# Slots of a mixture of experts found pair by pair in the attention loop, rows scattered instead of gathered, two copies on another engine

## What was changed

The slots are computed for two batches at a time inside the loop (`places` on TensorE, `place` on VectorE), eight batches behind, so `LAG` is 28. GpSimd scatters the rows of each pair, four indirect transfers of 128 rows a pair, to their slots in a DRAM array `xs_d`; each row carries its destination code as a 129th column, and the array is filled beforehand with a background from a constant (2.6 MB, one transfer issued by the SyncE queue ahead of the first expert weights). The tiles of slots then come by plain transfers issued by SyncE, and `dest` is read from the 129th column. The search by 0/1 matrices and the gathers are gone. The copies of `oT` and `xcT` out of PSUM in the loop are made by ScalarE where VectorE made them; the second choice of an expert stands later in the loop; the weights of the two experts are computed after the last turn.

```diff
+LAG = 28
+XROWS = E * STRIDE + 2 * TOK
...
-            for u in range(2):
-                sp.wait_ge(s["c_xcopy"], (u + 1) * B // 2 + 2)
-                half = slice(u * B // 2, (u + 1) * B // 2)
-                sp.dma_start(xn2_d.rearrange("(p n) d -> p n d", p=128)[:, half, :], xn[:, half, :]).then_inc(s["st_xn2"], 16)
+            def tile(t, j):
+                g = t * GT + j
+                sp.dma_start(xg[:, j, :], xs_d[bass.ds(g * 128, 128), :]).then_inc(ld_xg[j], 16)
+
+            sp.wait_ge(s["st_xs"], 16 * 2 * B)
+            for j in range(GT):
+                tile(0, j)
...
+                        for j in range(NEED[u + 1] if 0 < u < GE - 1 else 0 if u == 0 else GT, NEED[u + 2] if u < GE - 2 else GT):
+                            sp.wait_ge(s["dest_ready"], t * GT + j + 1)
+                            tile(t + 1, j)
...
+            pool.tensor_copy(xr[:, n, 0:D], xn[:, n, 0:D]).then_inc(s["c_xcopy"], 1)
+
+        def scatter_rows(pool, n):
+            pool.wait_ge(s["c_place"], n + 2)
+            for m in (n, n + 1):
+                for k, rows in ((0, xn), (1, xr)):
+                    pool.indirect_dma_start(xs_d, bass.IndirectOffsetOnAxis(ap=qi[:, k, m:m + 1], axis=0), rows[:, m, :],
+                                            None).then_inc(s["st_xs"], 16)
...
+        def place(dve, n):
+
+            two = slice(n, n + 2)
+            links = [n // 2 * 5]
+
+            def link(ins):
+                ins.then_inc(s["c_pos"], 1)
+                links[0] = links[0] + 1
+                dve.wait_ge(s["c_pos"], links[0])
+
+            dve.wait_ge(s["c_posps"], n // 2 + 1)
+            before_them = bank[0][:, 0:2 * E].rearrange("p (o b e) -> p o b e", o=1, e=E).broadcast_to([128, 2, 2, E])
+            link(dve.tensor_tensor(r1[:], oh[:, :, two, :], before_them, ALU.mult))
+            link(dve.tensor_reduce(pos[:, :, two], r1[:], AX.X, ALU.add))
+            link(dve.tensor_tensor(q1[:, :, two], pos[:, :, two], code[:, :, two], ALU.subtract))
+            link(dve.scalar_tensor_tensor(q1[:, :, two], left[:, :, two], -float(STRIDE), q1[:, :, two], ALU.mult, ALU.add))
+            link(dve.scalar_tensor_tensor(q1[:, :, two], pos[:, :, two], float(CAP), q1[:, :, two], ALU.is_lt, ALU.mult))
+            dve.scalar_tensor_tensor(qi[:, :, two], code[:, :, two], float(E * STRIDE), q1[:, :, two], ALU.add,
+                                     ALU.add).then_inc(s["c_place"], 2)
+
+        def places(pe, n):
+            pe.wait_ge(s["c_csum"], n + 2)
+            wait(pe, s["c_pos"], n // 2 * 5)
+            pe.matmul(bank[0][:, 0:2 * E], before_b[:], cnt[:, n:n + 2, :].rearrange("p b e -> p (b e)"), start=True, stop=False)
+            pe.matmul(bank[0][:, 0:2 * E], ones_b[:], csum[:, n:n + 2, :].rearrange("p b e -> p (b e)"), start=False,
+                      stop=True).then_inc(s["c_posps"], 1)
...
+                if u == 0 and there(b - 8, B):
+                    for n in (b - 8, b - 7):
+                        add_counts(pool, n)
...
-                if u == 1 and there(b - 7, B):
-                    for n in (b - 7, b - 6):
-                        add_counts(pool, n)
+                if u == 1 and there(b - 9, B):
+                    if b == 9:
+                        pool.wait_ge(s["st_bg"], 16)
+                    scatter_rows(pool, b - 9)
...
-            for g in range(AHEAD):
-                gather(g)
             for g in range(NMAP):
-                if g + AHEAD < NMAP:
-                    gather(g + AHEAD)
                 scatter(g)
...
+                if hg == 1 and there(b - 2, B):
+                    act.wait_ge(s["c_oT"], b - 1)
+                    act.activation(oT[:], bank[7][:, 0:T], ACT.Copy).then_inc(s["c_oTsb"], 1)
+                if hg == 1 and there(b - 4, B):
+                    act.wait_ge(s["c_xcT"], b - 3)
+                    act.activation(xcT[u][:], bank[1][:, XCT0:XCT0 + T], ACT.Copy).then_inc(s["c_xcsb"], 1)
...
-                if hg == 1 and there(b - 2, B):
-                    dve.wait_ge(s["c_oT"], b - 1)
-                    dve.tensor_copy(oT[:], bank[7][:, 0:T]).then_inc(s["c_oTsb"], 1)
...
-                if hg == 1 and there(b - 4, B):
-                    transposed(dve, b - 4, u)
                 if hg == 1 and u == 0 and there(b - 6, B):
                     choose(dve, b - 6, 0)
-                if hg == 2 and u == 0 and there(b - 6, B):
-                    choose(dve, b - 6, 1)
+                if hg == 1 and u == 1 and there(b - 7, B):
+                    choose(dve, b - 7, 1)
+                if hg == 2 and u == 0 and there(b - 8, B):
+                    place(dve, b - 8)
...
-            st.link(dve.tensor_tensor(qi[:], q2[:], q1[:], ALU.add))
-
-            qj = sC[:].bitcast(I32).rearrange("p (k b) -> p k b", k=2)
-            dve.tensor_scalar(qj, qi[:], 7, None, ALU.arith_shift_right)
-            st.link(dve.tensor_scalar(qi[:], qi[:], 127, None, ALU.bitwise_and))
-            dve.tensor_copy(slot_row[:].rearrange("p (k b) -> p k b", k=2), qi[:])
-            st.link(dve.tensor_copy(slot_col[:].rearrange("p (k b) -> p k b", k=2), qj))
-            dve.wait_ge(s["st_zero"], 16 * 8)
-            cols = slot_col[:].rearrange("p (i o) -> p i o", o=1).broadcast_to([128, 32, NMAP])
-            dve.tensor_tensor(ohcol[:], iota_b[:, 0:NMAP].rearrange("p (o m) -> p o m", o=1).broadcast_to([128, 32, NMAP]),
-                              cols, ALU.is_equal).then_inc(s["tok_cols"], 1)
-            dve.wait_ge(s["tok_cols"], 1)
-            tp = tilepos_b[:, 0, :].rearrange("p (i o) -> p i o", o=1).broadcast_to([128, 32, NMAP])
-            dve.tensor_tensor(tokrhs[:, :, 0, :], ohcol[:], tp, ALU.mult)
-            for q in range(0, 32, 8):
-                dve.tensor_tensor(ohrow[:, q:q + 8, :], iota_b[:].rearrange("p (o m) -> p o m", o=1).broadcast_to([128, 8, 128]),
-                                  slot_rows[:, q:q + 8, :], ALU.is_equal).then_inc(s["xnT_sb"], 1)
-            dve.wait_ge(s["seq_pe"], 8)
-
-            V0, V1 = bank[6][:, 0:NMAP], bank[6][:, NMAP:2 * NMAP]
-            st.link(dve.scalar_tensor_tensor(tokf[:], V0, 0.0, empty[:], ALU.is_equal, ALU.mult))
-            st.link(dve.tensor_tensor(tokf[:], tokf[:], V0, ALU.add))
-            st.link(dve.scalar_tensor_tensor(dest[:], V1, float(B), tokf[:], ALU.mult, ALU.add))
-            st.link(dve.tensor_scalar(dest[:], dest[:], 1, None, ALU.subtract))
-            dve.tensor_scalar(tok[:], dest[:], TOK - 1, None, ALU.bitwise_and).then_inc(s["tok_ready"], 1)
...
+                dve.tensor_copy(dest[:, bass.ds(t * GT + j, 1)], xg[:, j, D:]).then_inc(s["dest_ready"], 1)
...
+                if hg == 1 and u == 0 and there(b - 8, B):
+                    if there(b - 2, B):
+                        pe.wait_ge(s["c_o"], b - 1)
+                    places(pe, b - 8)
...
-            pe.wait_ge(s["seq_dve"], 9)
-            pe.wait_ge(s["c_csum"], B)
-            pe.matmul(bank[5][:], before_b[:], cnt[:].rearrange("p b e -> p (b e)"), start=True, stop=False)
-            pe.matmul(bank[5][:], ones_b[:], csum[:, 0:B, :].rearrange("p b e -> p (b e)"), start=False, stop=True).then_inc(s["seq_pe"], 1)
-
-            pe.wait_ge(s["tok_pool"], 1)
-            for i in range(32):
-                if i % 8 == 0:
-                    pe.wait_ge(s["xnT_sb"], 5 + i // 8)
-                ins = pe.matmul(bank[6][:, 0:2 * NMAP], ohrow[:, i, :], tokrhs[:, i].rearrange("p w n -> p (w n)"), start=i == 0, stop=i == 31)
-            ins.then_inc(s["seq_pe"], 1)
```

More of the change, by code:

```diff
@@ L124, in program @@
         x1 = sb("x1", [128, B, D])
-        xn = sb("xn", [128, B, D])
+        xn = sb("xn", [128, B, D + 1])
+        xr = sb("xr", [128, B, D + 1])
         vflat = sb("vflat", [128, B * H * (HD + 1) + 24])
@@ L207, in program @@
         eps = sb("eps", [128, 2])
-        xc = [sb(f"xc{u}", [128, D]) for u in range(2)]
         xcT = [sb(f"xcT{u}", [128, T]) for u in range(2)]
-        lg, rank = sb("lg", [128, 2, E]), sb("rank", [128, 2, E])
+        lg, rank = sb("lg", [128, 4, E]), sb("rank", [128, 2, E])
         flag_f = sb("flag_f", [128, 1])
         flag = sb("flag", [128, 1], I32)
-        r1 = in_room("experts", [128, B, E])
+        r1 = sb("r1", [128, 2, 2, E])
         top = sb("top", [128, 2, B])
@@ L264, in program @@
         ld_qk = [sem(f"ld_qk{u}") for u in range(2)]
-        st_kd = [sem(f"st_kd{j}") for j in range(B // 4)]
         st_ys = [sem(f"st_ys{r}") for r in range(RING)]
@@ L425, in _ @@
             for u in range(8):
-                sp.dma_start(background[:, u * 512:(u + 1) * 512], zeros).then_inc(s["zero_bg"], 16)
+                sp.dma_start(background[:, u * 512:(u + 1) * 512], zeros[:]).then_inc(s["zero_bg"], 16)
             sp.wait_ge(s["zero_bg"], 160)
@@ L500, in logits @@
             dve.wait_ge(s["c_lg"], n + 1)
-            dve.tensor_tensor(lg[:, u, :], bank[7][:, 2 * D:2 * D + E], gate_b[:], ALU.add).then_inc(s["c_lgsb"], 1)
```

(57 more changed lines are left out.)

63 lines of the change are left out of this document (22 added, 41 removed).

## The program it belongs to

```
x = x + tanh(g_xattn[0]) * xattn(layernorm(x), ctx_1024, ...)   # attention scores smoothed by 3x3 kernels made from ctx
x = x + tanh(g_ffn[0]) * ffn(layernorm(x), ...)

def ffn(x, gate_w, gate_b, w1, b1, w2, b2):          # E = 32, K = 2, D = 128, F = 512
    xt = x.reshape(-1, D)                            # 2048 tokens
    C = int(math.ceil(T * K / E * 1.2))              # 154 slots an expert
    probs = softmax(xt @ gate_w + gate_b)
    top_w, top_i = top_k(probs, K)
    w = top_w / sum(top_w, axis=-1, keepdims=True)
    flat_e = top_i.reshape(-1)
    pos_all = cumsum(one_hot(flat_e, E), axis=0) - 1
    pos = take_along_axis(pos_all, flat_e[:, None], axis=1)[:, 0]
    valid = pos < C
    xe = zeros((E, C, D)).at[flat_e, where(valid, pos, C)].add(repeat(xt, K, axis=0), mode='drop')
    he = gelu(einsum('ecd,edf->ecf', xe, w1) + b1[:, None, :])
    ye = einsum('ecf,efd->ecd', he, w2) + b2[:, None, :]
    y_flat = ye[flat_e, minimum(pos, C - 1)] * valid[:, None]
    return (y_flat.reshape(T, K, D) * w[..., None]).sum(axis=1)
```

## Where the time went without the edit

| what | value |
|---|---|
| time, median of 3 runs | 408.73 us (407.95 to 409.1) |
| the profiled execution's own time | 412.18 us |
| its span in the profile | 410.3 us |
| TensorE matmul busy | 316.3 us (77%) |
| VectorE busy | 266.4 us (65%) |
| ScalarE busy | 208.7 us (51%) |
| GpSimd busy | 184.6 us (45%) |
| chain that ended last, by engine | PE 38%, DVE 29%, ACT 8%, POOL 8%, DMA 8%, issue 7% |

### Profiler output for the unedited kernel

The page is one execution under the profiler, slowest core; times in us unless marked ns, Lnnn a source line. Parts: engine busy times, 40 slices in busy tenths (PEclk is TensorE's granted clock), DMA queues, the critical chain, the costliest instruction groups (busy, mean ns, idle before and its releaser), DMA issues.

```text
span 410.3 us, 7758 instructions
## 1 busy us (share of the span) xinstructions
PE 316.3 (77%) x2191; PEld 230.6 (56%) x2191; DVE 266.4 (65%) x947; ACT 208.7 (51%) x640; POOL 184.6 (45%) x342
## 2 busy tenths in 40 slices
PE   2659899799999989899898998310399798888910
PEld 2548655465566656555565555200299798778900
DVE  0999364777788898989889786859323233323326
ACT  1056746588877767676676778010035344334400
POOL 3023500444444435554153524303477777777730
PEclk9955978999999999999899999755579899999975
DMA  7778063376521111111121300010048767663136
GB/s 213 191 252 274 17 240 113 105 227 187 160 86 60 58 59 59 51 37 32 60 58 59 104 7 2 16 40 0 22 131 276 237 219 235 203 220 126 53 127 206
DMA packets 56549, 49.45 MB, mean 121 GB/s; under 512 B 7823, under 2 KB 44735, under 8 KB 56383
## 3 DMA queue, kind: packets, MB, share of 16 engines
q1 hardware_dynamic: 51566, 42.56, 33.8%
q0 software_dynamic: 2560, 5.25, 4.1%
q10 hardware_dynamic: 2384, 1.18, 1.0%
HBM read 32.07 MB, written 13.11 MB: 110 GB/s over the span
## 4 chain that ended last, share of the span: by engine, by line
PE 38%; DVE 29%; ACT 8%; POOL 8%; DMA 8%; issue 7%; DVEq 1%; SPq 0%; ACTq 0%; POOLq 0%
PE bank L1218 7%; DVE room L901 6%; DMA ys_d<-eh_all,dest 4%; POOL x L638 4%; PE bank L1407 4%; PE bank L1399 4%; PE bank L1274 4%; ACT p L677 4%; POOL ys_d L644 3%; PE bank L1237 3%; PE bank L1297 3%; DVE pre L867 3%; DVE room L904 2%; ACT room L659 2%; PE bank L1217 2%
## 5 line engine op out<-in xcount | busy, mean ns | idle before, releaser
L677 ACT ACTIVATE p<-bank,room 128x128 f32<-128x128 f32 x256 | 73.2, 371 | 19.1 <-DVE room L904 17.6
L786 ACT ACTIVATE room<-bank,b 128x154 f32<-128x154 f32 x128 | 39.5, 390 | 73.6 <-PE bank L1399 73.6
L1218 PE MATMUL bank<-eh_all,pre 128*128 128x512 f32 x128 | 66.7, 603 | 0.0
L901 DVE TENSOR_REDUCE room<-bank 128x4 f32<-128x512 f32 x64 | 44.0, 688 | 12.7 <-PE bank L1218 12.0
L671 ACT ACTIVATE pT<-bank 128x512 f32<-128x512 f32 x64 | 38.2, 597 | 25.9 <-PE bank L1224 25.6
L1224 PEld LDWEIGHTS bank<-ident,p 128*128 128x128 f32 x256 | 32.3, 142 | 33.8 <-issue 32.8
L638 POOL DMA_INDIRECT x<-xn_d,tok x40 | 38.8, 970 | 18.6 <-issue 11.0
L644 POOL DMA_INDIRECT ys_d<-eh_all,dest x40 | 39.4, 985 | 12.4 <-issue 11.3
L558 POOL TENSOR_TENSOR room<-vflat,room 128x128 f32<-128x128 f32 x16 | 6.5, 408 | 80.4 <-ACT room L681 80.4
L1399 PE MATMUL bank<-room,w1r 128*128 128x154 f32 (+1 forms) x256 | 41.2, 306 | 0.0
L1407 PE MATMUL bank<-room,w2r 128*128 128x154 f32 x256 | 40.2, 300 | 0.0
(11 more groups left out here) (220 smaller groups left out, 622.3 us busy)
## 6 DMA issues: line engine op xcount, KB each, us to landing
w1r<-in_w SPq DMA_DIRECT2D x32, 256.0 KB, 3.9
w2r<-in_w SPq DMA_DIRECT2D x32, 256.0 KB, 3.3
kd<-pre SPq DMA_DIRECT2D x12, 256.0 KB, 3.1
eh_all<-kd SPq DMA_DIRECT2D x64, 48.0 KB
pre<-qd SPq DMA_DIRECT2D x64, 48.0 KB
ys_d<-ohcol SPq DMA_DIRECT2D x8, 256.0 KB, 3.1
eh_all<-ohcol SPq DMA_DIRECT2D x8, 256.0 KB, 2.7
pre<-ys_d SPq DMA_DIRECT2D x8, 256.0 KB, 5.3
```

What stands on the lines that cost most here:

```text
L677: ins = act.activation(p[hg % 2][:, hh, :], bank[2 + hg % 2][:, hh * T:(hh + 1) * T], ACT.Exp, bias=nm[u][:, h:h + 1])
L786: ins = act.activation(he[u % 2][:, c, :], bank[2 * (u % 2) + c // 2][:, (c % 2) * CAP:(c % 2 + 1) * CAP], ACT.Gelu, bias=b1[:, e, c:c + 1])
L901: dve.tensor_reduce(nraw[:, hs], bank[2 + hg % 2][:].rearrange("p (h t) -> p h t", h=GHEADS), AX.X, ALU.max, negate=True).then_inc(s["dve_ ...
L1218: pe.matmul(bank[2 + hg % 2][:], qs[u][:, hg, :], kbd[u][:, :, hg, :], start=False, stop=True).then_inc(s["c_conv"], 1)
```

## A guess before measuring

Bound by VectorE and its round trips with TensorE and ScalarE in the loop, a serial chain between loop and experts, and GpSimd in the experts; 408.7 - 11 - 11 = 387 us, range 378 to 397.

## On the chip

Change in run time: -3.1%.

| | before | changed |
|---|---|---|
| median of the timed runs | 408.66 us (407.95 to 409.1, 4 runs) | 397.73 us (393.69 to 401.29, 4 runs) |
| ratio to before | 1 | 0.9692, 95% interval 0.9651 to 0.9732 |
| the profiled execution's own time | 412.18 us | 398.23 us |
| its span in the profile | 410.3 us | 396.0 us |

A forecast was written before the change was run, and what follows sets the result against it.

The forecast's parts named there:

- Experts: Expert stage: without gathers GpSimd leaves the chain and TensorE's 2.33 us an expert sets the pace; about 11 us saved.
- Between loop and experts: From last choice to first expert's matmuls: of 27.5 us some 13 us remain; about 11 us saved after the drain's share.
- the longer drain: After the loop: the longer drain and GpSimd's scatters inside it give back perhaps 3 us of the saving.
- Loop: Loop: VectorE loses about 9 us of copies, gains place at about 1.4 us for each of four pairs; 0, within 4 us.
- The strongest way to a slower kernel: Loop: the 32 row scatters hold up the round trips by 1.3 us each, adding 41 us, 428 us; slower 0.03.
- The transfer of the background: Background transfer to DRAM: should fall into idle DMA time; no term in the sum.

## Review

### Why the prediction was right in direction and too low in time

The forecast was 387 us, 22 us less than before, from two equal terms, the experts and the part ahead of them. The gain was 12.6 us, little over half of that. The median of 397.7 us lies just above the upper end of the stated 378 to 397 us; the time by the ratio, 396.1 us, lies just inside it. One of the two terms came true and the other did not.

**The main cause of the gain.** The gathers left GpSimd's order in the expert stage, and that took 13.2 us off it (87.8 to 74.6 us from the first expert to the last); it reaches the total only because the two PSUM copies moved to ScalarE. With the copies put back on VectorE, and all else of the change in place, the kernel took 410.3 us, ratio 1.0028 to before (0.9993 to 1.0062), with the expert stage still at 74.3 us: the loop was 13.5 us longer than before and ate the gain. With the copies on ScalarE the loop was only 3.5 us longer, and the kernel took 397.7 us.

**Experts, forecast 11 us less: the mechanism was right, the size 2 us short.** The prediction had GpSimd hold the experts back with a gather and a scatter for each tile, 2.57 us, and TensorE set the pace without the gathers. TensorE now takes 2.37 us an expert on average. When GpSimd was given two copies within SBUF beside each scatter, 2.30 us a tile with no gather, the kernel took 415.1 us: from the first expert to the end it took 114.8 us, against 98.1 in the changed kernel and 111.9 in the kernel before. The size was short since the product at 384.1 us in the kernel before was read as that of the last expert, and it was the one ahead of it: the last began at 386.2.

**Between loop and experts, forecast 11 us less: measured 1.3 us less. This is the step that failed.** The prediction took 27.5 us between the last choice and the first expert, let 13 us remain, and gave the longer drain 3 us. The 27.5 us became 16.8 (281.1 to 297.9 us), of which 3.3 us is the count of the last pair waiting behind the scatters of the pair before. But the last choice itself came later: 35.5 us after the start of batch 15, where before it was 26.1. So 9.4 us went into the drain and not 3. A pair is scattered nine batches late, so five of eight pairs, 20 scatters at 1.27 us with the gap, are still to come at the loop's end, about 25 us of GpSimd in order with the layernorm and count steps that VectorE needs. With half of the scatters left out, the stretch from batch 15 to the first expert went from 52.3 to 41.7 us, the last choice came 29.8 us after the start of batch 15, and the kernel took 384.8 us. With the counts moved ahead of the scatters the stretch took 52.9 us and the kernel 399.2, with the layernorm step moved too 50.0 and 396.1, so the number of scatters set the stretch and their order little. The pieces of the drain were summed as if GpSimd were free for them.

The Trainium skill, page "Perfetto Trace Analysis", section on the DMA instruction of GpSimd (SWDGE), says that the profiler's end of such an instruction is where the descriptors are made, not where the data has moved. The trace agrees: GpSimd is busy for 0.96 us with the last row scatter, and the rows land 2.29 us after it began, 1.33 us after GpSimd was done. What moving rows by GpSimd costs is thus its own busy time first, and that adds up in its order even when nobody waits for the data.

**Loop, forecast 0 within 4 us: measured 3.5 us longer, in the range, but by two large parts that nearly cancel, and so by luck.** The prediction took 9 us of copies off VectorE and put about 6 us of placing on it. With the copies put back on VectorE, the rest of the change (placing, scatters and the later second choice) made the loop 13.5 us longer than before, and the move of the copies gave 10.0 us of it back. In the kernel before, the move of the copies by itself was worth 4.3 us (403.5 us, ratio 0.9895).

At full clock the rest of the change costs 1.3 us a pair of batches (23.9 against 22.6 us), and 1.1 us of it stands already in the pair ahead of the first placing and the first scatter. The larger part is TensorE's clock. With the copies on VectorE and the rest of the change in place, TensorE waits up to 2.3 us for ScalarE's and VectorE's part, and the granted clock was 0.86 to 0.91 over batches 7 to 11 and 13, which took 13.7 to 14.6 us each; batch 12, at 1.00, took 12.4. A product that takes 0.87 us at the upper level, 2.4 GHz, takes 1.62 us when the clock is at the lower, 1.2 GHz. The prediction had no term for it. Two batches at a clock of 0.88 (13.86 and 13.91 us, where they take 11.8 and 12.1 at full clock) are as much as the changed kernel's own 3.5 us. What makes the clock fall isn't settled: with half of the scatters left out TensorE waited up to 2.2 us as often, and the clock stayed at 1.00 through the loop.

The Trainium skill, page "TensorE: Matmul & The Clock Gate", Part 1, puts it that the throttled state is the default and that activity releases it. By that rule a wait of TensorE can be paid twice, once as the wait and once in the matmuls behind it. The trace agrees where the 1.62 us of one product, against 0.87, follow such a wait; the changed kernel has nine waits of this kind, up to 2.2 us, and its clock fell in two batches only.

**The strongest way to a slower kernel, scatters that hold up the loop by 1.3 us each, 428 us,** didn't come true. Only 12 of the 32 lie before batch 15, and in the batches at full clock nothing is lost to them: with half of the scatters left out, batches 8 and 9 took 11.78 and 12.09 us, as in the changed kernel (11.77 and 12.09). The loop's hazard lay on VectorE, and ScalarE held it off by taking the copies; the scatters cost their time behind the loop.

**The transfer of the background** (2,580 KB, 11.4 us to landing) cost nothing that shows, as forecast: batch 0 came at 75.2 to 79.0 us in the profiles with it, and at 75.4 and 79.1 in the two without. The change also makes the SyncE queue wait for a later store of keys than it needs (11.5 us of waits for these stores from 80 to 130 us in the profile). Batches 2 and 3 took 10.6 and 10.5 us with it and 10.5 and 10.3 without, so it costs a few tenths at most; it wasn't tried by itself.

### What to carry to other kernels

Work moved from a serial tail into a pipelined loop, some batches late, leaves that many batches of it in the drain: count the instructions of the slowest engine that are still to come at the loop's end before counting the tail as saved. Where one engine's order holds an issue for each tile and that engine sets the pace, take the issue off it; the 1.3 us of a gather a tile was 13 us of the stage. And when a change loads the engine that TensorE waits for in a loop, relieve that engine in the same change: here about 0.5 us of copies a batch cost 0.1 to 0.7 us where the clock stayed up, and 1.4 to 2.5 us where it was at 0.86 to 0.91.

### What was not expected of the hardware

- Half a microsecond a batch of copies on VectorE decided over 10.0 us of the loop: 0.54 us times 16 is 8.6 us, and in the kernel before the same move gave 6.1 us in the loop of the profile and 4.3 us in the time. The difference goes with the granted clock (0.86 to 0.91 in batches 7 to 11 with the copies on VectorE, 1.00 there in the changed kernel).
- The clock did not follow the length of TensorE's waits alone. Three kernels with the same instructions in the loop had low batches at 12 and 13, 7 to 9, and 12 and 13; with half of the scatters left out, and waits as long (nine, up to 2.2 us), no batch was low.
- A copy of 128x512 float32 within SBUF took GpSimd 0.62 us, where its copies of 128x256 in the context stage took 0.50 us on average in the kernel before and 0.58 in the changed one: twice the data cost little more. The copy had been estimated at 1 us, so one such copy beside each scatter of output rows left GpSimd at 1.76 us a tile, off the path, and the kernel at 396.4 us.
- With GpSimd loaded by two such copies a tile but the tiles fed by the SyncE queue, TensorE got ahead of the scatters: the last expert's first product began at 377.1 us and the last scatter was issued at 396.1 us. Most of the delay appeared behind the last expert (35.8 us to the end, 23.5 in the changed kernel) and not in TensorE's stage (78.9 against 74.6).
